# A cross-attention and routed-expert layer: the weighted sum computed turned, a tile's last MATCH_REPLACE moved behind the next tile's first MAX8

## The chip, the cores and the metric

The kernel runs on one core of one Trainium2 chip. The metric is the device time in microseconds of one execution; a profiled execution comes with it, taken by the hardware profiler, and its times are those quoted below.

## The reference

Sixteen batches of 512 tokens (64 tiles of 128) attend to a memory of 1601 rows; only the 32 best scores of a token count. Then each token goes to two of sixteen experts, and through a shared network. Cut to what matters here:

```python
q, k, v = query @ Wq.T + bq, mem @ Wk.T + bk, mem @ Wv.T + bv      # query = layernorm(x)
scores = einsum('btd,bsd->bts', q, k) / sqrt(256)
vals, idx = top_k(scores, 32)                                       # the others become -inf
ctx = einsum('bts,bsd->btd', softmax(masked_scores), v)
x = x + ctx @ Wo.T + bo
# then x = x + experts(layernorm(x)): router softmax, best 2 of 16, plus a shared network
```

The kernel folds Wq and Wk into one matrix (Aqk) and Wv and Wo into another (Cvo), so that the probabilities weigh the rows of the memory itself, and the product with Cvo follows.

## The kernel before

The span has three stages: attention with the router (about 40 to 1135 us, and a tail to 1185), the experts' tiles (to about 1420) and the shared network with the final sum. The change touches the first.

Attention is a software pipeline that is written out by hand. Each engine has a function `step(t, b, j, par)`, t the tile (0 to 63), b the batch, j = t mod 4. Two batches make the body of a hardware loop (`walk`); the first and the last ones are unrolled. In step t

- PE computes the scores of tile t (L1184, into scoreP), turns the unnormalized context att of tile t-3 (L1270) and multiplies it by Cvo (L1184, outP), turns the probabilities of tile t-2 in four groups of 128-row chunks (L1275), and sums memory rows weighed by them over 13 chunks (L1335: the probabilities are the stationary operand, 257 columns of memory stream, the last one being ones, so that it yields the softmax's denominator). An f32 product takes two passes, a transpose one.
- ACT copies the scores (L729, L732), attT (L740) and the turned probabilities (L769), takes the exponential of `rest` (L777, exp_rest) and of the scores (L782, exp_score) of tile t-1, and copies att (L805).
- DVE finds the 32 best scores of tile t in four rounds: MAX8 (L989, L1003) and MATCH_REPLACE (L997, L1007), which strikes out the eight found, in `rest`. Between them stand small operations, `beside(i)`, i = 0 to 7: i = 3 the reciprocal (L921), i = 4 the residual (L927) of tile t-3.
- POOL subtracts the two exponentials (L567), which leaves only the 32 probabilities, and does router work and scatters.

All turns go through two PSUM banks, turnP, in rotation: PE's `give` waits until ACT has read what stood there two turns before, and ACT's `take` waits for the turn. So ACT's program order also binds PE's.

Beside this run, by j: j = 0 the router for batch b-2 (xn2 turned at L1234, logits by a 512-column product with 16 output rows, copied as logitT at L749 and turned back at L1305), j = 2 the turn of the next batch's normalized rows, and j = 3 the next batch's query products (L1184, copied at L689, copy_qT) and the turns of its memory (L1227, copied at L679, copy_memT): eight turns, spread over the step by MEM_BESIDE and MEM_LATE. The memory of a batch is loaded by SP one batch ahead (L395). Buffers are double: score, rest, best, mem, memT.

Of the kernel before, what the change touches and what calls it, by code (L numbers as in the profile page):

```python
# [49 lines left out]
def xattn_moe_kernel(nc, x, ctx_1024, Wq, bq, Wk, bk, Wv, bv, Wo, bo, Wr, Wg, Wu, Wd, Sg, Su, Sd, out):  # L50
# [33 lines left out]
    TK = 2 * ROUNDS  # L84
# [3 lines left out]
    BATCH_TURNS = TPB * (NG + 1) + PREP_TURNS + DC + 2 + 1  # L88
# [4 lines left out]
    MEM_BESIDE, MEM_LATE = ((0,), (1,), (2, 3), (4, 5)), (6, 7)  # L93
# [8 lines left out]
    with ExitStack() as ctx:  # L102
# [14 lines left out]
        mem = sb("mem", [P, 2, SC, D + 1])  # L117
# [10 lines left out]
        logitT = hid[0:E, 0, :]  # L128
        att = sb("att", [P, 2, D + 1])
# [3 lines left out]
        rowc = sb("rowc", [P, 2, TPB])  # L133
        rsum = sb("rsum", [P, 2])
# [80 lines left out]
        assert E // 2 * 2 * F <= SC * (D + 1) and E // 2 * D <= DC * S  # L215
# [48 lines left out]
        s_topk = sem("topk_step")  # L264
        s_exp = sem("exps_done")
# [4 lines left out]
        s_att = sem("att_copied")  # L270
# [27 lines left out]
        s_held = {k: sem(f"held_{k}") for k in ("pool", "dve", "pe")}  # L298
# [92 lines left out]
        def _(sp):  # L391
# [3 lines left out]
            def load_mem(b, par):  # L395
                src = ctx_1024[bass.ds(b, 1), :, :]
                sp.dma_start(mem[:, par, 0:SF, 0:D],
                             src[:, 0:SF * P, :].rearrange("a (c p) d -> p (a c) d", p=P)).then_inc(s_mem[par], 16)
                sp.dma_start(mem[0:SR, par, SF, 0:D],
# [80 lines left out]
        def _(pool):  # L480
# [8 lines left out]
            nc.gpsimd.memset(mem[:, :, :, D:D + 1], 1.0).then_inc(s_const, 1)  # L489
# [8 lines left out]
            pool.wait_ge(s_const, 9)  # L498
# [148 lines left out]
        def _(act):  # L647
# [71 lines left out]
            def step(t, b, j, par):  # L719
# [777 lines left out]
```

## Time and profile before

| | us |
|---|---|
| median of 3 runs | 1662.08 (1660.39 to 1662.13) |
| profiled execution | 1660.77, its span 1659.0 |
| PE busy, whole span | 1530.6 (92%) |
| DVE busy | 1311.5 (79%) |
| ACT busy | 846.5 (51%) |
| POOL busy | 715.7 (43%) |
| mean granted TensorE clock | 0.973 of full speed |

Busy time of PE counts the time in which a matmul was under way; matmuls overlap in the pipeline, so the pitch from one group's start to the next tells more than a duration. A timeline row gives the start, the time until the group's end, how many instructions it merges, and in brackets the idle time before it with what ended that.

### The profile page before, as it was taken

The numbers are of one execution on the slowest core, as the hardware profiler recorded it, in microseconds if no ns is written. First come the engines' busy times: TensorE is split into PE (matmuls) and PEld (weight loads), VectorE is DVE, ScalarE is ACT, GpSimd is POOL, SyncE is SP. The second block draws the span as 40 slices with busy tenths as digits, with TensorE's granted clock in tenths as the row PEclk, the third lists the DMA queues.
The fourth block names the chain that finished last, engine by engine and source line by source line (L and its number), as shares of the span: only waits on it lengthen the run. The fifth ranks groups of instructions, "written<-read, shape, count | busy, mean of one in ns | idle before, by whom it ended". The sixth has DMA issues, their size and how long they took to land.

```text
span 1659.0 us, 27562 instructions
## 1 busy us (share of the span) xinstructions
PE 1530.6 (92%) x6885; PEld 1089.6 (66%) x6886; DVE 1311.5 (79%) x2247; ACT 846.5 (51%) x1561; POOL 715.7 (43%) x931
## 2 busy tenths in 40 slices
PE   6799999999999999999999999997299999989997
PEld 4466667667676666766666666665177777756664
DVE  1999999999999999989999999994344444447887
ACT  3455556565565655656556565554155555532211
POOL 3324355555455455554555545544500000036775
PEclk9899999999999999999999999998599999999999
DMA  5001102012020120201202011021654444424444
GB/s 162 0 1 53 53 13 66 26 53 79 14 65 25 52 78 13 65 26 52 78 13 65 25 52 65 14 64 34 206 158 147 146 142 140 135 86 136 140 136 146
DMA packets 111551, 125.50 MB, mean 76 GB/s; under 512 B 10295, under 2 KB 103278, under 8 KB 111470
## 3 DMA queue, kind: packets, MB, share of 16 engines
q1 hardware_dynamic: 77230, 71.08, 14.0%
q0 software_dynamic: 12352, 33.59, 6.4%
q10 hardware_dynamic: 21888, 19.93, 3.4%
q8 instruction: 29, 0.48, 0.1%
q14 instruction: 52, 0.43, 0.1%
HBM read 78.42 MB, written 46.14 MB: 75 GB/s over the span
## 4 chain that ended last, share of the span: by engine, by line
PE 82%; DVE 7%; issue 5%; ACT 3%; POOL 1%; DMA 0%; SPq 0%; DVEq 0%; ACTq 0%; POOLq 0%
PE scoreP L1184 33%; PE pvP L1335 19%; PE outP L1184 7%; PE turnP L1275 6%; PE turnP L1184 5%; PE pvP L1184 4%; PE turnP L1227 2%; DVE work L1007 2%; PE turnP L1407 2%; PE turnP L1234 2%; DVE best L1003 1%; ACT attT L740 1%; DVE work L997 1%; PE scoreP L1420 1%; DVE best L989 1%
## 5 line engine op out<-in xcount | busy, mean ns | idle before, releaser
L1335 PE MATMUL pvP<-mem,probT 128*128 128x257 f32 (+1 forms) x1664 | 405.5, 384 | 0.0
L567 POOL TENSOR_TENSOR work<-work 128x1024 f32<-128x1024 f32 (+1 forms) x128 | 220.6, 1745 | 403.8 <-ACT work L782 403.8
L1184 PE MATMUL scoreP<-memT,qT 128*128 128x512 f32 (+1 forms) x1024 | 358.5, 502 | 2.9 <-ACT work L732 1.7
L1003 DVE MAX8 best<-work 128x8 f32<-128x1601 f32 x192 | 349.8, 1822 | 9.6 <-DVE work L997 1.1
L1007 DVE MATCH_REPLACE8 work<-best,work 128x1601 f32<-128x1601 f32 x192 | 347.8, 1811 | 1.8 <-issue 1.8
L1335 PEld LDWEIGHTS pvP<-mem,probT 128*128 128x128 f32 (+1 forms) x1664 | 305.4, 192 | 52.4 <-issue 12.8
L1184 PEld LDWEIGHTS scoreP<-memT,qT 128*128 128x128 f32 x1024 | 189.9, 189 | 150.1 <-issue 123.3
L641 POOL DMA_INDIRECT work<-expert_out,gidx x128 | 126.4, 987 | 330.4 <-issue 311.0
L769 ACT ACTIVATE probT<-turnP 128x512 f32<-128x512 f32 (+1 forms) x256 | 132.4, 517 | 262.2 <-PE turnP L1275 262.2
L1275 PE MATMUL turnP<-ident,work 128*128 128x128 f32 (+1 forms) x832 | 137.7, 280 | 41.8 <-ACT attT L740 27.2
L989 DVE MAX8 best<-work 128x8 f32<-128x1601 f32 x64 | 116.3, 1817 | 53.5 <-ACT work L732 53.5
L1083 DVE SCALAR_TENSOR_TENSOR xnT<-xnT,scoreP 128x128 f32<-128x128 f32 x144 | 41.5, 288 | 142.4 <-ACT xnT L833 142.4
L558 POOL DMA_INDIRECT expert_in<-xn,slot_i x128 | 129.4, 1011 | 45.4 <-issue 31.1
L1275 PEld LDWEIGHTS turnP<-ident,work 128*128 128x128 f32 (+1 forms) x832 | 98.7, 142 | 66.5 <-ACT attT L740 41.6
L997 DVE MATCH_REPLACE8 work<-best,work 128x1601 f32<-128x1601 f32 x64 | 115.9, 1811 | 0.0
L1184 PE MATMUL scoreP<-mem,Sgu_sb 128*128 128x512 f32 x256 | 112.8, 593 | 0.8 <-ACT mem L863 0.8
L777 ACT ACTIVATE work<-work,negmax 128x1601 f32<-128x1601 f32 x64 | 103.9, 1624 | 12.6 <-DVE work L1007 10.8
L782 ACT ACTIVATE work<-work,negmax 128x1601 f32<-128x1601 f32 x64 | 103.6, 1619 | 0.0
L1184 PE MATMUL scoreP<-work,qT 128*128 x288 | 89.4, 393 | 8.3 <-issue 4.9
L1184 PE MATMUL scoreP<-mem,qT 128*128 x288 | 88.4, 390 | 0.0
L833 ACT ACTIVATE xnT<-scoreP 128x128 f32<-128x128 f32 x144 | 40.0, 278 | 94.2 <-PE scoreP L1184 94.2
L729 ACT ACTIVATE work<-scoreP,rowc 128x1024 f32<-128x1024 f32 x64 | 71.3, 1114 | 30.2 <-PE scoreP L1184 27.4
(172 smaller groups left out, 2226.8 us busy)
## 6 DMA issues: line engine op xcount, KB each, us to landing
mem<-in_ctx_dram SPq DMA_DIRECT2D x16, 1536.0 KB
mem<-expert_in SPq DMA_DIRECT2D x144, 128.0 KB, 2.0
expert_out<-work ACTq DMA_DIRECT2D x144, 128.0 KB, 1.7
res<-in_x_dram SPq DMA_DIRECT2D x16, 512.0 KB, 7.0
out_dram<-res SPq DMA_DIRECT2D x15, 512.0 KB, 3.2
expert_in<-xn,slot_i POOLq DMA_INDIRECT x128, 2.4
memT<-in_L_ffn_Wd_dram SPq DMA_DIRECT2D x2, 1024.0 KB
work<-expert_out,gidx POOLq DMA_INDIRECT x128, 2.8
```

The lines of the kernel that those rows point to most:

```text
L558: nc.gpsimd.indirect_dma_start(out=expert_in[:, :], out_offset=bass.IndirectOffsetOnAxis(ap=slot_i[:, q, n, k:k + 1], axis=0), in_=xn2[:, ...
L567: nc.gpsimd.tensor_tensor(prob[:, a:z], prob[:, a:z], rest[:, j % 2, a:z], ALU.subtract).then_inc(s_masked, 1)
L641: nc.gpsimd.indirect_dma_start(out=gath[:, h * TPB + r, k, :], out_offset=None, in_=expert_out[:, :], in_offset=bass.IndirectOffsetOnAxis( ...
L769: nc.scalar.activation(probT[0:r, g[0]:g[-1] + 1, :], src[0:r, 0:len(g) * P].rearrange("p (c n) -> p c n", n=P), ACT.Copy).then_inc(s_turn ...
L777: nc.scalar.activation(rest[:, q, :], rest[:, q, :], ACT.Exp, bias=negmax[:, q:q + 1]).then_inc(s_exp, 1)
L989: nc.vector.max(best[:, q, 0:8], score[:, q, :]).then_inc(s_topk, 1)
L997: nc.vector.match_replace(rest[:, q, :], best[:, q, 0:8], score[:, q, :], GONE).then_inc(s_topk, 1)
L1003: nc.vector.max(b8, rest[:, q, :]).then_inc(s_topk, 1)
L1007: nc.vector.match_replace(rest[:, q, :], b8, rest[:, q, :], GONE).then_inc(s_topk, 1)
L1184: mm = pe.matmul(to, lhsT, rhs, start=(n == 0), stop=(n == len(terms) - 1))
L1275: mm = pe.transpose(to[0:rows(c), n * P:(n + 1) * P], prob[:, c * P:c * P + rows(c)], ident[:])
L1335: mm = pe.matmul(pvP[:, 0:D + 1], probT[0:rows(c), c, :], mem[0:rows(c), mq, c, :], start=(c == 0), stop=(c == SC - 1))
```

## The change

It computes the weighted sum turned: the memory's chunk is the stationary operand, in two halves of 128 columns, and the turned probabilities stream (128 columns). The result comes out as attT, so the transposes of att go. Half 0 is summed where the sum stood; half 1 behind the four groups, and in j = 3 between the memory's turns, which all move there (MEM_BEHIND). The column of ones goes; the denominator is the sum of the exponentials of the 32 best scores (best_exp), accumulated by ACT. The router's logits come out token by token, as 8 products of 16 columns (two passes each), with no turn back. On DVE the fourth MATCH_REPLACE of tile t-1 stands in step t behind the first MAX8 of tile t, and has its own semaphore, s_last; ACT's exp_rest waits for it. In j = 3 exp_rest now stands ahead of the query and memory copies, and exp_score between those of the first query and the second.

```diff
--- before.py
+++ after.py
@@ -81,16 +81,17 @@
...
-    TK = 2 * ROUNDS
+    TK = 2 * ROUNDS - 1
...
-    MEM_BESIDE, MEM_LATE = ((0,), (1,), (2, 3), (4, 5)), (6, 7)
+    MEM_BEHIND = (0, 1), (2, 3, 4, 5, 6, 7)
@@ -394,9 +397,9 @@
...
-                sp.dma_start(mem[:, par, 0:SF, 0:D],
+                sp.dma_start(mem[:, par, 0:SF, :],
@@ -486,7 +489,6 @@
...
-            nc.gpsimd.memset(mem[:, :, :, D:D + 1], 1.0).then_inc(s_const, 1)
@@ -732,33 +734,19 @@
...
-                if live(t, 3, NT):
-                    src = take()
-                    if since(t, 4):
-                        act.wait_ge(s_proj, t - 3)
-                    nc.scalar.activation(attT[:], src[:, 0:D].rearrange("p (c n) -> p c n", c=DC), ACT.Copy).then_inc(s_turnread, 1)
...
-                    if j == 0 and live(b, 2, B):
...
                         if i < DC:
                             nc.scalar.activation(xn2T[:, i, :], src[:], ACT.Copy).then_inc(s_turnread, 1)
                         if i == 2:
-                            nc.scalar.activation(logitT, src[0:E, :], ACT.Copy).then_inc(s_turnread, 1)
-                        if i == 3:
                             nc.scalar.activation(logit[:], src[:, 0:TPB * E].rearrange("p (j e) -> p j e", e=E),
                                                  ACT.Copy).then_inc(s_turnread, 1)
                             signal(s_logit)
...
-                    if j == 3 and live(b, -1, B):
-                        if i < DC:
-                            copy_qT(i)
-                        for m in MEM_BESIDE[i]:
-                            copy_memT((par + 1) % 2, m)
@@ -774,6 +762,9 @@
...
                         act.wait_ge(s_topk, t * TK)
+                        nc.scalar.activation(best_exp[:], best[:, q, :], ACT.Exp, bias=negmax[:, q:q + 1],
+                                             accum_out=best_sum[:, q:q + 1]).then_inc(s_bsum, 1)
+                        act.wait_ge(s_last, t)
                         nc.scalar.activation(rest[:, q, :], rest[:, q, :], ACT.Exp, bias=negmax[:, q:q + 1]).then_inc(s_exp, 1)
@@ -787,33 +778,32 @@
...
-                    if j == 3 and i == 1:
-                        exp_rest()
+                exp_rest()
                 if j != 3:
-                    exp_rest()
                     exp_score()
                 if j == 1 and live(b, 2, B):
                     act.wait_ge(s_shift, b * 2 - 2)
                     nc.scalar.activation(rexp[:], rexp[:], ACT.Exp).then_inc(s_rexp, 1)
                 beside(NG - 1)
+                if j == 3:
+                    for i in range(DC):
+                        if live(b, -1, B):
+                            copy_qT(i)
+                            for m in MEM_BEHIND[i]:
+                                copy_memT((par + 1) % 2, m)
+                        if i == 0:
+                            exp_score()
                 if live(t, 2, NT):
                     act.wait_ge(s_pv, t - 1)
-                    if since(t, 4):
-                        act.wait_ge(s_proj, t - 3)
-                        act.wait_ge(s_rsum, t - 3)
-                    nc.scalar.activation(att[:, j % 2, :], pvP[:, 0:D + 1], ACT.Copy).then_inc(s_att, 1)
...
-                if j == 3 and live(b, -1, B):
-                    for m in MEM_LATE:
-                        copy_memT((par + 1) % 2, m)
-                if j == 3:
-                    exp_score()
@@ -910,15 +900,17 @@
...
+            def reciprocal_sum(t, j):
+                q = j % 2
+                dve.wait_ge(s_bsum, t - 1)
+                if since(t, 4):
+                    dve.wait_ge(s_res, t - 3)
+                nc.vector.reciprocal(rsum[:, q:q + 1], best_sum[:, q:q + 1]).then_inc(s_rsum, 1)
...
-                if i == 3:
-                    dve.wait_ge(s_att, t - 2)
-                    if since(t, 5):
-                        dve.wait_ge(s_res, t - 4)
-                    nc.vector.reciprocal(rsum[:, q:q + 1], att[:, q, D:D + 1]).then_inc(s_rsum, 1)
@@ -967,6 +959,12 @@
...
+            def last_replace(t, q):
+                dve.wait_ge(s_topk, t * TK + TK)
+                dve.sem_inc(s_held["dve"], 1)
+                nc.vector.match_replace(rest[:, q, :], best[:, q, 8 * ROUNDS - 8:8 * ROUNDS], rest[:, q, :], GONE).then_inc(s_last, 1)
@@ -978,6 +976,8 @@
...
+                    if i == 3 and live(t, 2, NT):
+                        reciprocal_sum(t, j)
@@ -985,9 +985,15 @@
...
+                    if since(t, 2):
+                        dve.wait_ge(s_bsum, t - 1)
                     dve.sem_inc(s_held["dve"], 1)
                     nc.vector.max(best[:, q, 0:8], score[:, q, :]).then_inc(s_topk, 1)
                     beside(0)
+                if live(t, 1, NT):
+                    last_replace(t - 1, (j - 1) % 2)
+                if live(t, 0, NT):
                     if since(t, 2):
                         dve.wait_ge(s_exp, t * 2 - 2)
@@ -1002,9 +1008,10 @@
                         dve.sem_inc(s_held["dve"], 1)
                         nc.vector.max(b8, rest[:, q, :]).then_inc(s_topk, 1)
                         beside(2 * n)
-                        dve.wait_ge(s_topk, k0 + 2 * n + 1)
-                        dve.sem_inc(s_held["dve"], 1)
-                        nc.vector.match_replace(rest[:, q, :], b8, rest[:, q, :], GONE).then_inc(s_topk, 1)
+                        if n < ROUNDS - 1:
+                            dve.wait_ge(s_topk, k0 + 2 * n + 1)
+                            dve.sem_inc(s_held["dve"], 1)
+                            nc.vector.match_replace(rest[:, q, :], b8, rest[:, q, :], GONE).then_inc(s_topk, 1)
                         beside(2 * n + 1)
                 else:
                     for i in range(2 * ROUNDS):
@@ -1262,19 +1269,18 @@
...
-                if live(t, 3, NT):
-                    pe.wait_ge(s_att, t - 2)
-                    to = give()
-                    attT_copied = turn.now()
-                    for c in range(DC):
-                        mm = pe.transpose(to[:, c * P:(c + 1) * P], att[:, (j - 3) % 2, c * P:(c + 1) * P], ident[:])
-                    mm.then_inc(s_turn, 1)
...
+                def weigh(h, chunks, mq):
+                    for c in chunks:
+                        mm = pe.matmul(pvP[:, h * P:(h + 1) * P], mem[0:rows(c), mq, c, h * P:(h + 1) * P],
+                                       probT[0:rows(c), c, :], start=(c == 0), stop=(c == SC - 1))
+                    return mm
@@ -1295,32 +1301,22 @@
...
-                            product(give(marks["xn2T"])[0:E, :], [(Wr_sb[:, k, :], xn2T[:, k, :]) for k in range(DC)]).then_inc(s_turn, 1)
-                            marks["logitT"] = turn.now()
-                        if i == 3:
-                            to = give(marks["logitT"])
-                            pe.sem_inc(s_held["pe"], 1)
+                            to = give(marks["xn2T"])
                             for n in range(TPB):
-                                mm = pe.transpose(to[:, n * E:(n + 1) * E], logitT[:, n * P:(n + 1) * P], ident[0:E, 0:E])
+                                mm = product(to[:, n * E:(n + 1) * E],
+                                             [(xn2T[:, k, n * P:(n + 1) * P], Wr_sb[:, k, :]) for k in range(DC)])
                             mm.then_inc(s_turn, 1)
...
-                    if j == 3 and live(b, -1, B):
-                        if i < DC:
-                            query(i)
-                        for m in MEM_BESIDE[i]:
-                            turn_mem(b + 1, (par + 1) % 2, m)
...
-                    pe.wait_ge(s_turnread, attT_copied)
...
                     product(outP[:, 0:D], [(attT[:, k, :], Cvo[:, k, :]) for k in range(DC)]).then_inc(s_proj, 1)
@@ -1331,17 +1327,24 @@
...
                 for i, g in enumerate(GROUPS):
                     if live(t, 2, NT):
                         pe.wait_ge(s_turnread, copied[i])
-                        for c in g:
-                            mm = pe.matmul(pvP[:, 0:D + 1], probT[0:rows(c), c, :], mem[0:rows(c), mq, c, :],
-                                           start=(c == 0), stop=(c == SC - 1))
-                        if i == NG - 1:
-                            mm.then_inc(s_pv, 1)
+                        weigh(0, g, mq)
                         if i + 2 < NG:
                             if i == 0:
                                 pe.wait_ge(s_masked, t * 2 - 2)
                             copied.append(turn_prob(GROUPS[i + 2]))
                     beside(i)
+                done = 0
+                if j == 3 and live(b, -1, B):
+                    for i in range(DC):
+                        query(i)
+                        for m in MEM_BEHIND[i]:
+                            turn_mem(b + 1, (par + 1) % 2, m)
+                            if done < SC - 2:
+                                weigh(1, range(done, done + 2), mq)
+                                done += 2
+                if live(t, 2, NT):
+                    weigh(1, range(done, SC), mq).then_inc(s_pv, 1)
@@ -1354,9 +1357,6 @@
...
-                if j == 3 and live(b, -1, B):
-                    for m in MEM_LATE:
-                        turn_mem(b + 1, (par + 1) % 2, m)
```

## Rows read from the trace of the kernel before

**Rows 1.** Windows, one batch: length; busy PE, PEld, DVE, ACT, POOL; clock; DMA; GB/s:

```profile
653.69:722.80 69.11, 66.74 (x306) 47.52 (x306) 64.80 (x92) 41.43 (x66) 36.45 (x49) 1.00 0.14 47
```

**Rows 2.** Timeline of PE, steps j = 3 (end), 0, 1, 2:

```profile
639.93 1.88 PE L1184 MATMUL turnP<-xnT,Aqk 128*128 128x512 f32 x4
...
641.65 0.60 PE L1227 MATMUL turnP<-ident,mem 128*128 128x128 f32 x4
...
647.14 5.62 PE L1184 MATMUL scoreP<-memT,qT 128*128 128x512 f32 x16
...
664.94 5.65 PE L1184 MATMUL scoreP<-memT,qT 128*128 128x512 f32 x16
...
670.65 0.60 PE L1275 MATMUL turnP<-ident,work 128*128 128x128 f32 x4
...
671.70 0.66 PE L1275 MATMUL turnP<-ident,work 128*128 128x128 f32 x4 [0.45 <-ACT attT L740]
...
673.06 1.90 PE L1335 MATMUL pvP<-mem,probT 128*128 128x257 f32 x8
...
674.80 0.60 PE L1275 MATMUL turnP<-ident,work 128*128 128x128 f32 x4
...
675.23 1.91 PE L1335 MATMUL pvP<-mem,probT 128*128 128x257 f32 x8
...
679.26 5.54 PE L1184 MATMUL scoreP<-memT,qT 128*128 128x512 f32 x16
...
694.74 5.60 PE L1184 MATMUL scoreP<-memT,qT 128*128 128x512 f32 x16
```

**Rows 3.** Timeline of DVE, the same batch:

```profile
653.69 1.83 DVE L989 MAX8 best<-work 128x8 f32<-128x1601 f32 x1 [1.80 <-ACT work L732]
...
667.82 0.25 DVE L950 MAX8 rtop<-logit 128x8 f32<-128x16 f32 x2 [1.21 <-ACTq L658]
...
672.19 1.81 DVE L989 MAX8 best<-work 128x8 f32<-128x1601 f32 x1
...
688.32 1.81 DVE L989 MAX8 best<-work 128x8 f32<-128x1601 f32 x1
...
698.09 0.47 DVE L927 SCALAR_TENSOR_TENSOR res<-outP,rsum,res 128x256 f32 x1
...
704.37 1.82 DVE L989 MAX8 best<-work 128x8 f32<-128x1601 f32 x1
```

**Rows 4.** Timeline of ACT, the first tiles and step j = 3:

```profile
56.56 1.63 ACT L777 ACTIVATE work<-work,negmax 128x1601 f32<-128x1601 f32 x1 [10.49 <-DVE work L1007]
...
710.90 0.69 ACT L689 ACTIVATE qT<-turnP,a_bias 128x512 f32<-128x512 f32 x1 [1.45 <-PE turnP L1184]
...
711.97 1.63 ACT L777 ACTIVATE work<-work,negmax 128x1601 f32<-128x1601 f32 x1
...
713.51 1.09 ACT L679 ACTIVATE memT<-turnP 128x512 f32<-128x512 f32 x2
```

**Rows 5.** Timeline of PE, setup and tail:

```profile
12.83 1.40 PE L1184 MATMUL pvP<-bcols,work 128*128 128x1 f32 x12
...
21.20 1.07 PE L1234 MATMUL turnP<-ident,xn 128*128 128x128 f32 x8 [2.79 <-ACT xn L699]
...
23.07 5.21 PE L1184 MATMUL turnP<-xnT,Aqk 128*128 128x512 f32 x8 [0.80 <-ACT xnT L683]
...
1146.86 0.69 PE L1270 MATMUL turnP<-ident,att 128*128 128x128 f32 x2 [3.25 <-ACT att L805]
```

**Rows 6.** Windows of PE alone, tail: length; busy; clock; DMA; GB/s:

```profile
1129.00:1130.00 1.00, 0.11 (x1) 0.50 0.00 0
...
1144.00:1146.00 2.00, 0.00 (x0) 0.93 0.00 0
```

**Rows 7.** Timeline of DVE, first MAX8 of batches 2 and 15:

```profile
169.79 1.82 DVE L989 MAX8 best<-work 128x8 f32<-128x1601 f32 x1
...
1068.82 1.83 DVE L989 MAX8 best<-work 128x8 f32<-128x1601 f32 x1 [1.76 <-ACT work L732]
```

More of the change, by code:

```diff
@@ L116, in xattn_moe_kernel @@
         res = sb("res", [P, NT, D])
-        mem = sb("mem", [P, 2, SC, D + 1])
+        mem = sb("mem", [P, 2, SC, D])
         memT = sb("memT", [P, 2, DC, SP])
@@ L127, in xattn_moe_kernel @@
         hid = sb("hid", [P, FC, T])
-        logitT = hid[0:E, 0, :]
-        att = sb("att", [P, 2, D + 1])
         attT = sb("attT", [P, DC, P])
@@ L133, in xattn_moe_kernel @@
         rowc = sb("rowc", [P, 2, TPB])
+        best_exp = sb("best_exp", [P, 8 * ROUNDS])
+        best_sum = sb("best_sum", [P, 2])
         rsum = sb("rsum", [P, 2])
@@ L212, in reuse @@
             return of[:, at[0] - n:at[0]]
-        assert E // 2 * 2 * F <= SC * (D + 1) and E // 2 * D <= DC * S
+        assert E // 2 * 2 * F <= SC * D and E // 2 * D <= DC * S
         Wgu1_sb = reuse(flat_mem, E * 2 * F).rearrange("p (e f) -> p e f", e=E)
@@ L264, in xattn_moe_kernel @@
         s_topk = sem("topk_step")
+        s_last = sem("last_eight_replaced")
         s_exp = sem("exps_done")
@@ L269, in xattn_moe_kernel @@
         s_pv = sem("pv_done")
-        s_att = sem("att_copied")
+        s_bsum = sem("best_exps_summed")
+        s_att = sem("attT_copied")
         s_proj = sem("proj_done")
@@ L296, in xattn_moe_kernel @@
         s_scat = [sem(f"rows_scattered{i}") for i in range(2)]
-        s_held = {k: sem(f"held_{k}") for k in ("pool", "dve", "pe")}
+        s_held = {k: sem(f"held_{k}") for k in ("pool", "dve")}
         s_count = sem("counts_summed")
@@ L734, in step @@
                                          bias=rowc[:, par, j:j + 1]).then_inc(s_score, 1)
-                if live(t, 3, NT):
-                    src = take()
-                    if since(t, 4):
-                        act.wait_ge(s_proj, t - 3)
-                    nc.scalar.activation(attT[:], src[:, 0:D].rearrange("p (c n) -> p c n", c=DC), ACT.Copy).then_inc(s_turnread, 1)
                 def beside(i):
-                    if j == 0 and live(b, 2, B):
+                    if j == 0 and i <= DC and live(b, 2, B):
                         src = take()
@@ L798, in step @@
                 beside(NG - 1)
+                if j == 3:
[6 more added lines that the diff above has]
+                            exp_score()
                 if live(t, 2, NT):
                     act.wait_ge(s_pv, t - 1)
-                    if since(t, 4):
-                        act.wait_ge(s_proj, t - 3)
-                        act.wait_ge(s_rsum, t - 3)
-                    nc.scalar.activation(att[:, j % 2, :], pvP[:, 0:D + 1], ACT.Copy).then_inc(s_att, 1)
+                    if since(t, 3):
+                        act.wait_ge(s_proj, t - 2)
+                    nc.scalar.activation(attT[:], pvP[:, 0:D].rearrange("p (c n) -> p c n", c=DC), ACT.Copy).then_inc(s_att, 1)
                 if j == 2 and live(b, 2, B):
@@ L901, in meanvar1 @@
                     nc.vector.bn_aggr(meanvar[:, n, :], stats[:, n, :]).then_inc(s_ln, 1)
-            dve.wait_ge(s_const, 11)
+            dve.wait_ge(s_const, 10)
             dve.wait_ge(s_bcol, 2)
@@ L1172, in _ @@
         def _(pe):
-            pe.wait_ge(s_const, 11)
+            pe.wait_ge(s_const, 10)
             pe.wait_ge(s_small, 16 * 8)
@@ L1322, in step @@
                 if live(t, 3, NT):
-                    pe.wait_ge(s_turnread, attT_copied)
+                    pe.wait_ge(s_att, t - 2)
                     if since(t, 4):
```

6 lines of the change are left out of this document (3 added, 3 removed).

## The prediction

> **What bounds the kernel now.** I read one batch of the attention stage first, since it fills the span from 40 to 1135 us. In 69.1 us TensorE is busy 66.7 and VectorE 64.8 [rows 1], so two engines are nearly full and a gain on one ends soon at the other. The timelines tell which is ahead. VectorE works without a gap from its MAX8 at 653.69 until the next batch, save 1.80 us ahead of that MAX8 (it waits for ScalarE's score copy) and 1.21 us ahead of the router's MAX8 [rows 3]. TensorE waits for nobody but ScalarE, once a tile, at the second turn of the probabilities, because the attT copy stands ahead on ScalarE (0.45 us idle at 671.70) [rows 2]. So TensorE sets the pace, 69.19 us a batch ((1068.82 - 653.69) / 6) [rows 3, 7]. VectorE alone would need 69.1 - 1.8 - 1.2 = 66.1: that is all a faster TensorE can win, some 3 us in 69.
>
> **TensorE after the change.** A pass over 257 columns is given every 0.2175 us (8 in 1.74, 673.06 to 674.80), a transpose of 128 columns every 0.109 (4 in 0.43) [rows 2]. The weighted sum is 26 passes a tile today, 5.66 us. Turned, it is 52 passes of 128 columns, each with a weight load of its own. No such pass is in the trace. Bounds: 0.105 to 0.117, from the 12 one-column passes of the setup, which show little but the load (1.40 us in all) [rows 5]; upwards, a load shown for 0.19 us (a group's mean for f32 loads) that hid nothing. I take 0.109, the transposes' pitch, as they too carry a fresh 128x128 load each and stream 128 columns: 5.67 us, so no change. What goes: the two att transposes (0.22 a tile) and the stall behind them (670.65 to 671.70 is 1.05 for work of 0.435, so 0.615) [rows 2]. The router's 4 passes, 4 transposes and the copy between (about 2.3 us a batch) become 16 passes, 1.7 us. Steps j = 0, 1, 2 take 17.80, 14.32 and 15.48 us now [rows 2]; after it 16.0, 13.4 and 14.7. Step j = 3 is what remains of 69.2, 21.6; without stalls it holds scores 5.46, probability turns 1.42, output product 0.87, sum 5.67, two query products 3.44 (1.72 each) and 26 memory transposes 2.75: 19.6. In all 63.7 us, below VectorE's 66: VectorE becomes the bound, if nothing else comes.
>
> **VectorE.** It issues the same instructions. The last MATCH_REPLACE now fills the bubbles behind MAX8 (0.05 to 0.1 a tile), and the router's logits come before its turn, which takes the 1.21 us away. From the first MAX8 of j = 0 to that of j = 3: 17.29 + 16.13 + 16.05 = 49.5 [rows 3], I take 49.3. Added on ScalarE: a 32-column exponential a tile, removed: attT and logitT copies; it is busy 60% and both are hidden. The wait for that exponential ahead of MAX8 belongs to the tile two before and is long over. The memset and the 257th column cost nothing on any path; SP's loads are the same bytes, a batch ahead.
>
> **The new wait.** rest's exponential needs the last MATCH_REPLACE, which now stands behind the next tile's first MAX8. So it can't start before that MAX8's start + 1.72 + 0.08 (value load) + 1.81 + 0.04 (from VectorE to ScalarE, as at 56.56) = 3.65 us [rows 3, 4]. In j = 0, 1, 2 the chain from there (two exponentials 3.1, attT 0.3, row normalizing up to 2.1, score copies 1.9) ends 11 us behind the MAX8, for 16 to 17 until the next: covered. In j = 3 it isn't. ScalarE now has exp_rest ahead of the copy of the first query product, and all eight memory turns behind both; today that exponential stands between them and finds its input long done (711.97) [rows 4]. PE may turn memory piece 1 only when the query copy has freed its bank: 3.65 + 1.54 + 0.69 + 0.05 = 5.93 us behind the MAX8. Behind that point stand the turn (0.50 after a stall), five pairs of turn and sum (5 x 0.435 and 4 x 0.435), the second query (1.72), the short turns with their copy wait (about 0.7) and the last chunk (0.22): 7.07. Then the next batch's scores start, and its MAX8 6.55 later (647.14 to 653.69) [rows 2, 3]. So from MAX8 of j = 3 to MAX8 of j = 0: 5.93 + 7.07 + 6.55 = 19.55, where VectorE needs 16.5 and where it takes 18.4 today.
>
> **The sum without the clock.** Period 49.3 + 19.55 = 68.85, for 69.19. First two batches: today VectorE paces both (169.79 is without a wait) [rows 7]; each gains 3.3 us of detour less 0.7 of bubbles, +5.2. The next 13 batches, 899.0 today, take 895.1: -3.9. In the last one nothing of memory is turned and the logit wait goes: -2. The tail loses att's round over two engines, in three steps of 0.8 to 1: -3 (an estimate from the stall of rows 2). Total -3.7 on the profiled execution's 1660.77: 1657.1. The median of the runs stands 1.3 above it, so 1658.4.
>
> **The clock.** TensorE has now slack of 68.85 - 63.7 = 5 us a batch, and it lies in j = 3. The output product waits for the residual, which moves one MATCH_REPLACE later on VectorE: MAX8 of j = 2 + 10.24 + 1.81 + 0.1 = 12.15 [rows 3], about 1.5 us of stall. From there to memory turn 1 TensorE has 6.85 us of work, arriving at 19.0, and may go on at 16.0 + 5.93 = 21.9. So it stands still 2.9 us, whatever the sum above. In this trace idle stretches of such length are followed by half clock (1.2 GHz for 2.4). Behind 2.79 us idle, eight 512-column passes took 5.21 us where four take 1.88 and four more would add 1.72: 1.61 lost [rows 2, 5]. In the 3.25 us idle ahead of 1146.86 the grant begins to fall, and at 1129, behind another such stretch, it is 0.50 [rows 5, 6]. Stalls of half a microsecond leave it at 1.00 [rows 1, 2]. The time lost lies on the path that I just summed, ahead of the next scores. Bounds: nothing (no batch falls) and 1.61 in each of 15 batches, 24 us. I take 1.2, three quarters, since most stretches of this length should fall and a part of the half-clock time may pass in the stall: +18. **Forecast** 1658.4 + 18 = 1676.
>
> **A rule against the change.** The one-column and transpose rows put a load-and-stream pair at 0.11 us. The Trainium skill's page "TensorE: Matmul & The Clock Gate", section "Back-to-back issue gap", has it that in a stream of weight loads and matmuls the spacing is set by both: about 81 ns at 128 columns, where an isolated gap is 56. As a ratio, 1.45, on my 0.109 this would be 0.158 (an estimate from that page). The transposes of this trace, which are such a stream, don't agree.
>
> **Rivals.**
> 1. The clock stays at 2.4 GHz: 1658, from 1651 to 1665. For it: 2.9 us is the shortest stretch with a fall, and that one had little work around it. Against: both cases near it fell. 25%.
> 2. The passes don't reach 0.109, because load and stream of equal length don't overlap fully. TensorE's own 63.7 grows by 208 passes a batch times the excess and meets today's 69.19 at 0.135 us a pass. At 0.155 it needs 73.3 a batch, 4.1 more than today: 1662 + 16 x 4.1 = 1728, slower. The setup's 12 passes speak against it. 9%. The Trainium skill's page "TensorE: Matmul & The Clock Gate" would have it so by the ratio above.
> 3. The exponential doesn't hold the query copy up, as VectorE runs closer than I reckon, and VectorE alone sets the pace: 65.6 a batch, 1662 - 16 x 3.4 = 1608. The order of ScalarE's queue speaks against it. 6%.
> 4. Forecast, half clock in most batches: 1664 to 1690. 60%.
>
> **How the numbers follow.** 0.2% is 3.3 us, about what a measurement of this kernel can tell. Faster (below 1658.8): all of 3 and half of 1, with 0.02 of others, 0.21. Same: the rest of 1 and the lower edge of 4, 0.17. Slower: 0.62. The range must leave out 3 and most of 2: 1652 to 1692.
>
> **What would show it.** In a batch of the changed kernel: a stall of TensorE of about 3 us ahead of a memory turn in j = 3, released by the query copy; ScalarE's exp_rest there released by VectorE's MATCH_REPLACE; a granted clock of 0.5 just behind; passes of the sum every 0.11 us; no wait ahead of the probability turns; VectorE's only gap, 3 us, ahead of MAX8 of j = 0. If the grant stays 1.00, rival 1; if the sum takes over 7 us a tile, rival 2; if no stall at all, rival 3.

## The result, and the profile after

| | before | after |
|---|---|---|
| median of the runs | 1662.08 us (7 runs) | 1671.84 us (7 runs) |
| profiled execution, its span | 1660.77, 1659.0 | 1670.72, 1668.9 |
| PE busy | 1530.6 | 1506.9 |
| DVE busy | 1311.5 | 1299.0 |
| mean granted TensorE clock | 0.973 | 0.968 |

The ratio of after to before is 1.0066, with a 95% interval of 1.0046 to 1.0086: slower by 0.7%, 9.8 us, where I forecast 14 (1676). The sign and the range hold. The largest term of the 9.8 us is one that the forecast doesn't have, though, and the term that it counted on is all but missing from this profile: that the total came near is luck.

First VectorE, two batches in a row (timeline of DVE after; it answers to [rows 3]): the first MAX8 of the first batch, MAX8 of its j = 2 and j = 3 with the moved MATCH_REPLACE behind it, and the first MAX8 of the two batches that follow. Under it ScalarE's exp_rest of that j = 3, released by the moved MATCH_REPLACE (timeline of ACT):

```profile
597.13 1.83 DVE L992 MAX8 best<-work 128x8 f32<-128x1601 f32 x1 [10.16 <-ACT work L734]
...
630.16 1.81 DVE L992 MAX8 best<-work 128x8 f32<-128x1601 f32 x1
...
646.05 1.80 DVE L992 MAX8 best<-work 128x8 f32<-128x1601 f32 x1
...
647.83 1.82 DVE L966 MATCH_REPLACE8 work<-best,work 128x1601 f32<-128x1601 f32 x1
...
665.54 1.83 DVE L992 MAX8 best<-work 128x8 f32<-128x1601 f32 x1 [3.54 <-ACT work L734]
...
740.39 1.83 DVE L992 MAX8 best<-work 128x8 f32<-128x1601 f32 x1 [9.99 <-ACT work L734]
```

```profile
649.68 1.63 ACT L768 ACTIVATE work<-work,negmax 128x1601 f32<-128x1601 f32 x1 [3.17 <-DVE work L966]
```

The windows of these two batches (length; busy PE, PEld, DVE, ACT, POOL; clock; DMA; GB/s), as in [rows 1]:

```profile
597.13:665.54 68.41, 64.89 (x412) 52.15 (x411) 64.13 (x93) 41.66 (x70) 34.41 (x47) 1.00 0.14 42
665.54:740.39 74.85, 67.41 (x412) 53.13 (x411) 64.11 (x93) 41.76 (x70) 38.45 (x52) 0.95 0.16 50
```

Nine of the batches from 2 to 14 take 68.4 to 68.5 us; the other four, 5, 7, 9 and 11, take 74.5 to 75.1. Batches 5, 7, 9 and 11 are the ones behind which TensorE's hardware loop (two batches a pass, batches 4 to 13) jumps back. Second, TensorE in step j = 3 of both (timeline of PE):

```profile
642.35 1.10 PE L1191 MATMUL outP<-Cvo,attT 128*128 128x256 f32 x4 [0.90 <-DVE res L919]
643.29 1.05 PE L1281 MATMUL pvP<-probT,mem 128*128 128x128 f32 x8
644.18 0.60 PE L1275 MATMUL turnP<-ident,work 128*128 128x128 f32 x4
...
651.93 0.66 PE L1234 MATMUL turnP<-ident,mem 128*128 128x128 f32 x4 [2.44 <-ACT qT L691]
652.43 0.61 PE L1281 MATMUL pvP<-probT,mem 128*128 128x128 f32 x4
652.88 1.88 PE L1191 MATMUL turnP<-xnT,Aqk 128*128 128x512 f32 x4
...
731.59 7.79 PE L1191 MATMUL scoreP<-memT,qT 128*128 128x512 f32 x16 [3.98 <-issue]
```

The stall that I forecast is there in each batch: 2.44 us here, ahead of memory turn 1, ended by ScalarE's query copy. Behind it four 512-column passes take 1.88 us, which is full clock [rows 2]. The other stall, 3.98 us ahead of the next batch's scores, waits for no engine ("issue": nothing that the profile shows), and behind it sixteen passes take 7.79 us in place of 5.6 [rows 2]. Windows around it (same columns):

```profile
728.00:729.00 1.00, 0.00 (x0) 0.00 (x0) 1.00 (x3) 1.00 (x4) 0.78 (x1) 1.00 0.11 16
729.00:730.00 1.00, 0.00 (x0) 0.00 (x0) 1.00 (x1) 0.99 (x3) 0.00 (x0) 0.55 0.03 8
730.00:732.00 2.00, 0.41 (x1) 0.42 (x2) 0.40 (x3) 0.00 (x0) 0.52 (x2) 0.50 0.03 8
...
734.00:736.00 2.00, 2.00 (x4) 0.70 (x3) 0.00 (x0) 0.00 (x0) 1.39 (x3) 0.52 0.28 96
736.00:738.00 2.00, 2.00 (x8) 1.11 (x7) 0.00 (x0) 0.37 (x1) 0.56 (x1) 1.00 0.29 100
```

The grant is at 1.2 GHz from 729 to 736. Third, the waits, 300 to 1080 us (in total, times, longest):

```profile
PE turnP L1234 <- ACT qT L691: 26.8, 11, 2.4
PE scoreP L1191 <- issue: 16.5, 4, 4.3
PE outP L1191 <- DVE res L919: 9.6, 11, 0.9
```

and the instruction queue of the page, which held 29 packets and 0.48 MB in the same section of the page of before:

```profile
q8 instruction: 71, 1.16, 0.3%
```

So four times 4.1 us of standing still, and the rest of each 6.1 to 6.7 us at half clock: 25.8 us in all (74.48 + 75.02 + 74.85 + 75.05 - 4 x 68.4).

The instruction count that goes with this comes from the two programs: TensorE's loop body is 1337 instructions before and 1743 after, waits and the like included (a transpose is two, an f32 product four). The windows of one batch count 306 matmuls and 306 weight loads before [rows 1] and 412 and 411 after, so 1224 and 1646 of them in a body of two batches. The 52 short passes a tile in place of 26 long ones did that. My first theory from here: (a) the loop's end costs some 6 us a time since the body grew; (b) ScalarE's order in j = 3, exp_rest ahead of the query copy, costs the 2.4 us stall and makes the batch 68.4; (c) the clock may fall behind that stall.

### The profile page after: what moved, and what is told of

The parts are those of the page before. It is cut to its first block, busy times and chain, and to the rows that moved or that the text cites. A ratio compares the mean times of both kernels' runs of the same rounds, so it can differ in the third digit from the quotient of the medians.

```text
span 1668.9 us, 30720 instructions
## 1 busy us (share of the span) xinstructions
PE 1506.9 (90%) x8549; PEld 1165.3 (70%) x8550; DVE 1299.0 (78%) x2247; ACT 845.9 (51%) x1609; POOL 715.2 (43%) x930
## 4 chain that ended last, share of the span: by engine, by line
PE 52%; issue 26%; DVE 16%; ACT 3%; POOL 2%; DVEq 1%; DMA 1%; SPq 0%; ACTq 0%; POOLq 0%
PE scoreP L1191 24%; PE pvP L1281 7%; PE outP L1191 4%; PE pvP L1191 4%; DVE work L1003 4%; DVE work L966 4%; PE turnP L1191 4%; PE turnP L1234 3%; DVE work L1014 3%; PE turnP L1407 2%; DVE best L1009 2%; PE turnP L1275 1%; POOL expert_in L560 1%; PE scoreP L1420 1%; PE turnP L1436 1%
## 5 line engine op out<-in xcount | busy, mean ns | idle before, releaser
L1281 PE MATMUL pvP<-probT,mem 128*128 128x128 f32 (+1 forms) x3328 | 427.9, 277 | 0.0
L1281 PEld LDWEIGHTS pvP<-probT,mem 128*128 128x128 f32 (+1 forms) x3328 | 406.0, 193 | 3.8 <-ACT probT L757 0.2
L1191 PE MATMUL scoreP<-memT,qT 128*128 128x512 f32 (+1 forms) x1024 | 364.4, 508 | 18.2 <-issue 16.5
L757 ACT ACTIVATE probT<-turnP 128x512 f32<-128x512 f32 (+1 forms) x256 | 124.7, 514 | 138.1 <-PE turnP L1275 138.1
L1275 PE MATMUL turnP<-ident,work 128*128 128x128 f32 (+1 forms) x832 | 124.2, 276 | 20.2 <-POOL work L569 20.2
L1234 PE MATMUL turnP<-ident,mem 128*128 128x128 f32 (+1 forms) x416 | 67.6, 277 | 42.2 <-ACT qT L691 38.4
```

Source lines behind the costliest of these rows:

```text
L757: nc.scalar.activation(probT[0:r, g[0]:g[-1] + 1, :], src[0:r, 0:len(g) * P].rearrange("p (c n) -> p c n", n=P), ACT.Copy).then_inc(s_turn ...
L1191: mm = pe.matmul(to, lhsT, rhs, start=(n == 0), stop=(n == len(terms) - 1))
L1234: mm = pe.transpose(to[:, n * P:n * P + rows(c)], mem[0:rows(c), q, c, h * P:(h + 1) * P], ident[0:rows(c), 0:rows(c)])
L1275: mm = pe.transpose(to[0:rows(c), n * P:(n + 1) * P], prob[:, c * P:c * P + rows(c)], ident[:])
L1281: mm = pe.matmul(pvP[:, h * P:(h + 1) * P], mem[0:rows(c), mq, c, h * P:(h + 1) * P], probT[0:rows(c), c, :], start=(c == 0), stop=(c == S ...
```

## The experiments

**e1: TensorE's program written out, nothing else changed (after).**

```diff
+        def unrolled(eng, step, turn=None):
+            for t in range(NT + 2 * TPB):
+                step(t, t // TPB, t % TPB, t // TPB % 2)
...
-            walk(pe, step, turn)
+            unrolled(pe, step, turn)
```

> The changed kernel, with TensorE's program alone written out over all 64 tiles instead of the hardware loop over two batches; the other engines keep their loops. Theory (the gap is TensorE's own, at the end of its loop body, which has grown from 1337 to 1743 instructions, fetched anew when it jumps back): the four gaps of about 4 us ahead of the scores at 731.6 and its like vanish, with the half clock behind them; all 15 batches take 68.4 us, and the time falls by 4 x 6.4 = 26 us to 1646. Rival (the gap is a wait for scores, copies or data that the profile doesn't name): it stays, 1672.

Measured: 1656.8 us, ratio to before 0.9967 [0.9948, 0.9985]; its profiled execution is the shortest of its runs, 1648.17. The waits for "issue" ahead of scoreP are gone and all four batches are at 68.5 or, for one, at 70.04. In that one the clock fell behind the 2.43 us stall (timeline of PE, then windows):

```profile
572.23 0.66 PE L1238 MATMUL turnP<-ident,mem 128*128 128x128 f32 x4 [2.43 <-ACT qT L695]
...
573.17 3.26 PE L1195 MATMUL turnP<-xnT,Aqk 128*128 128x512 f32 x4
```

```profile
573.00:574.00 1.00, 1.00 (x6) 0.70 (x5) 0.85 (x2) 1.00 (x2) 0.92 (x2) 0.76 0.00 0
574.00:576.00 2.00, 2.00 (x3) 0.57 (x3) 1.92 (x4) 1.05 (x1) 1.54 (x6) 0.50 0.00 0
```

What follows: the loop's end is a cost of its own. The median, 1656.8, misses the 1646 of the theory and stands 8.6 us above the profile. (c) would explain it, if more such falls come in the other executions: the mean granted clock is 0.974 in the shortest of the ten (1648.17) and 0.965 in the longest (1663.53). e11 tests it batch by batch.

**e2: the MATCH_REPLACE back in its own tile (after otherwise).**

```diff
-                if live(t, 1, NT):
-                    last_replace(t - 1, (j - 1) % 2)
...
+                        else:
+                            last_replace(t, q)
```

> The changed kernel with the fourth MATCH_REPLACE back in its own tile; ScalarE's order and the turned sum stay. Theory (the moved MATCH_REPLACE holds up exp_rest, and so the first query copy and memory turn 1 in j = 3): the 2.4 us stall ahead of memory turn 1 vanishes, from MAX8 of j = 3 to MAX8 of j = 0 it is 16.3 to 17 us instead of 19.5 where no loop ends, and the batch 66 instead of 68.4. The loop's gaps remain, but VectorE covers a part. 1671.8 - 15 x 2.4, plus or minus the cover: 1620 to 1640. Rival (the order on ScalarE alone costs it, exp_rest's 1.5 us ahead of the query copy, not its lateness): 19.5 becomes 18.5 at best, 1655 to 1665.

Measured: 1635.46 us, ratio 0.9832 [0.9806, 0.9857]. ScalarE's exp_rest in j = 3 starts earlier against the queries, and TensorE's stall for the query copy shrinks from 2.44 to between 0.52 and 0.89 from the second batch on (timeline of PE, one of them):

```profile
631.72 0.66 PE L1233 MATMUL turnP<-ident,mem 128*128 128x128 f32 x4 [0.52 <-ACT qT L691]
```

Batches take 65.6 to 65.9, those with the loop's end 70.9 to 71.9. What follows: the change without the move is worth 1.7%, with its loop ends still in it; on top of it the move of one VectorE instruction costs 36 us (1671.84 - 1635.46), 2.8 a batch where no loop ends.

**e3: the move kept, exp_rest of j = 3 put behind the first query and memory copies on ScalarE, exp_score behind all of them.**

```diff
-                exp_rest()
                 if j != 3:
+                    exp_rest()
                     exp_score()
...
                         if i == 0:
+                            exp_rest()
+                        else:
                             exp_score()
```

> The changed kernel; in j = 3 ScalarE takes exp_rest behind the copies of the first query product and of memory turns 0 and 1, and exp_score behind all of them. The MATCH_REPLACE stays moved. Theory: the stall goes as in the run with it moved back, and VectorE keeps the filled bubbles: 65.5 to 66 a batch, 1615 to 1635. Rival (the wait moves on to the second query's copy, which then stands behind exp_rest): memory turn 3 stalls instead, the batch stays near 68, 1665 to 1672.

Measured: 1637.87 us, ratio 0.9856 [0.9832, 0.9880]. Batches take 66.0, those with the loop's end 71.2 to 72.8. The query copy now follows its product, and exp_rest finds its input ready (timeline of ACT):

```profile
625.06 0.69 ACT L691 ACTIVATE qT<-turnP,a_bias 128x512 f32<-128x512 f32 x1 [2.56 <-PE turnP L1193]
...
627.29 1.62 ACT L768 ACTIVATE work<-work,negmax 128x1601 f32<-128x1601 f32 x1
```

What follows: the 2.4 us take both, the moved instruction and exp_rest ahead of the query copy. To undo either one is enough, here the order on ScalarE, in e2 the move.

**e4: the move alone, on the kernel before.** The same `last_replace` with its semaphore, in before.

> The kernel before, with the MATCH_REPLACE move alone (semaphore and place as in the change), its sum and its order in j = 3 untouched. Theory (the move costs only through the order on ScalarE): exp_rest in j = 3 started 7.6 us behind the MAX8 there and may start at 3.65, so nothing waits; TensorE stays the bound: 1658 to 1662. Rival (the later exponential costs by itself, in the chain to the subtraction and the probability turns): TensorE stalls ahead of the probability turns, over 1668.

Measured: 1658.93 us, ratio 0.9988 [0.9973, 1.0003]; batches of 69.05 and 69.45 as before, since TensorE still sets the pace; only the first batch is shorter in its profile, 61.5 for 64.8. Over the runs the interval holds 1: no gain and no loss is shown there.

**e5: e3 and e1 together.**

> e3 (the 12 exps of the tile's rest in j=3 behind the first copies of the queries and the memory, the MATCH_REPLACE still moved) with TensorE's own program written out, which e1 did to the change alone. Theory (two separate costs, one from ScalarE's order in the last turn, one from TensorE's loop end): each batch takes the 66.0 us that e3 shows in batches without the loop's end, and the four batches of 71.2 to 72.8 lose their 5.2 to 6.8 us: 1637.9 - 4 x 5.9 = about 1614, 2.9% below the kernel before. There is no long stall of TensorE in j=3, so the clock doesn't fall in mid-batch. Rival (one cause behind both): with the stalls at the loop's end gone the time in which they let ScalarE and VectorE catch up is gone too, and each batch is longer: above 1625.

Measured: 1614.7 us, ratio 0.9729 [0.9713, 0.9745], the best kernel of the study. Batches take 66.0 to 66.7. One of them in a window, and its step j = 3 on TensorE, where from the second batch on nothing waits for the query copy any more:

```profile
565.64:631.65 66.01, 64.64 (x410) 51.74 (x409) 64.12 (x93) 40.75 (x69) 36.12 (x49) 1.00 0.16 50
```

```profile
616.96 0.60 PE L1240 MATMUL turnP<-ident,mem 128*128 128x128 f32 x4
617.40 0.61 PE L1287 MATMUL pvP<-probT,mem 128*128 128x128 f32 x4
617.91 0.66 PE L1240 MATMUL turnP<-ident,mem 128*128 128x128 f32 x4
...
625.14 5.55 PE L1197 MATMUL scoreP<-memT,qT 128*128 128x512 f32 x16
```

Two separate costs were to give 1614, from e3's time less the excess of its four loop-end batches, and they do. As differences of medians they don't add up: 57.1 us together (1671.84 - 1614.7), 15.0 (e1) and 34.0 (e3) apart. The 8 us between are near the 8.6 by which e1's median stands above its profile: in e1 the stall in j = 3 remains and the clock can fall behind it, in e5 it is gone. That this is the whole of the difference is not shown.

**e6: TensorE's program written out in the kernel before** (e1's edit).

> The kernel before with TensorE's own program written out, as e1 has it. Theory (the stall at the loop's end comes with the loop body of 1743 instructions that the change makes; at the 1337 of before the loop's end costs only its 0.4 to 0.7 us of idle time at four places): 0 to 3 us less than before, 1659 to 1662. Rival (any end of TensorE's loop costs the 6 us, and before has it too, hidden in its steps): about 25 us less, 1637.

Measured: 1657.62 us, ratio 0.9981 [0.9972, 0.9991]: 3.8 us less than the 1661.45 of before beside it, just over the 0 to 3 expected. The batches from 3 to 14 take 68.95, so the loop itself cost before 0.1 in one batch and 0.5 in the next. The rival, a gain of 25 us, falls: the loop's end was cheap as long as the body was short.

**e7, e9, e10: the kernel before with a longer loop body.** One-column matmuls that nobody reads, 13, 6 or 9 of them a turn, in TensorE's loop only; one execution each, read from its batches.

```diff
+                    if not isinstance(t, int):
+                        for _ in range(13):
+                            pe.matmul(outP[0:1, 2 * D - 1:2 * D], ident[:, 0:1], ones[:, 0:1], start=True, stop=True)
```

> The kernel before with 13 matmuls of one column (some 52 instructions) ahead of the output product in each turn of TensorE's loop only, so that its body grows from 1337 to about 1753 instructions, ten more than the change's. Nothing else changes. Theory (length of the loop's body decides): a stall of about 4 us ends in scoreP's products behind each of the four loop ends, with TensorE at half clock for some us behind it, 5 to 7 us a time, and packets on the instruction queue rise from 29 to about 70. Beside that the 13 matmuls cost some 0.1 us each at most, in the path, 5 us a batch and up to 50 in all; so it is read from the batches: those with the loop's end 5 to 7 us longer than those without. Rival (something that the change itself does at the loop's end, its order of work): the batches with and without the loop's end stay within 1 us of each other.

> e7 with 6 one-column matmuls a turn in place of 13: TensorE's loop body holds some 1529 instructions, between the 1337 of before (no stall of over a microsecond at the jump back) and the 1743 of the change (4 us idle). Read from the batches that end with the loop's jump (5, 7, 9 and 11) against those that don't (6, 8, 10 and 12). Theory (the body's length decides by a threshold): either the full 5 to 7 us or under 1 us, and packets on the instruction queue near 66 or near 29 with it. Rival (the stall grows with the length in proportion, from nothing at 1337): 2.5 to 3.5 us, half of e7's.

> e7 with 9 one-column matmuls a turn: a loop body of some 1625 instructions. Theory (threshold between 1337 and 1743): the full 5 to 7 us or under 1 us, which with e9 narrows where the threshold lies. Rival (in proportion): 3.5 to 4.5 us.

| kernel | body, instructions | packets on the instruction queue | batch without the loop's end | with it | difference |
|---|---|---|---|---|---|
| before | 1337 | 29 | 69.05 | 69.45 | 0.4 |
| e9, 6 matmuls | 1529 | 29 | 71.31 | 71.70 | 0.4 |
| e10, 9 matmuls | 1625 | 66 | 71.91 | 77.8 to 78.2 | 5.9 to 6.3 |
| e7, 13 matmuls | 1753 | 66 | 72.8 | 78.1 to 79.4 | 5.3 to 6.7 |
| after | 1743 | 71 | 68.41 | 74.5 to 75.1 | 6.1 to 6.7 |

(The matmuls cost 2.3 to 3.7 us a batch in the path, within the 5 that e7's expectation allowed, so the times, 1717.73, 1680.89 and 1717.35 us, say little by themselves.) At the loop's end, timeline of PE in e9:

```profile
586.74 5.64 PE L1184 MATMUL scoreP<-memT,qT 128*128 128x512 f32 x16 [0.29 <-ACT memT L679]
```

in e10, which has three matmuls a turn more:

```profile
603.29 8.07 PE L1184 MATMUL scoreP<-memT,qT 128*128 128x512 f32 x16 [3.40 <-issue]
```

and in e7:

```profile
602.40 7.08 PE L1184 MATMUL scoreP<-memT,qT 128*128 128x512 f32 x16 [3.94 <-issue]
```

What follows: this is not the change's order of work; the kernel before does the same once its body is long enough. It is a threshold, between 1529 and 1625 instructions, and not a cost in proportion. (The profile's totals bear the steps out: e9, e10 and e7 run 960, 1440 and 2080 instructions more than before, which is 24, 36 and 52 in each of 40 turns.) The packets rise at the same point, from 29 to 66, though the body grows by only 96 instructions from e9 to e10: it looks as if instructions were fetched again that weren't below that length. That this fetching at the jump is what TensorE stands still for is argued from that, not seen. The Trainium skill's page "Runtime: NRT & Kernel Launch", section "Instruction fetch mechanics", describes that cost: a taken branch whose target isn't in the window at hand forces a fetch, and the engine stalls. It gives TensorE's buffer as 2048 instructions, by which all five bodies would fit, and the window at hand as two blocks of 256 instructions, by which none would; in these runs the limit lies between.

**e8, e12, e11: how often the clock falls.** e8 and e12 are e1 with one or two more copies of the first query product by ScalarE, into a scratch buffer, ahead of the real one in j = 3. e11 is e1 once more.

```diff
+                for _ in range(again):
+                    nc.scalar.activation(hid[:, _ % 2, :], src[:], ACT.Identity, scale=SCALE, bias=a_bias[:, c:c + 1])
```

> e1 (the change with TensorE's program written out) with one more copy of 0.6 us by ScalarE ahead of the first query copy in j=3, so that TensorE's stall there grows from 2.4 to about 3.0 us. e1's profile shows the clock fall behind one such stall of fifteen, costing 1.6 us there. Theory (a longer stall brings the clock down more often): 15 x 0.6 = 9 us for the copy itself, 1657, and a fall behind more of the fifteen stalls, 1.6 us each, up to 1680 if behind all. Rival (the fall there is chance and has nothing to do with the stall's length): one or two falls as before, about 1657 to 1660.

> e8 with two extra copies by ScalarE ahead of the first query copy in j=3: TensorE's stall there is about 3.65 us, against 3.0 in e8 (six falls of the clock in fifteen batches, 1663.5 us) and 2.4 in e1 (one fall). Theory (a longer stall brings the clock down more often): 1646.6 + 18 us for the copies = 1665 and more than six falls at 1.6 us or more, 1676 to 1690. Rival (how often it falls doesn't depend on the length between 2.4 and 3.7 us): one to seven falls, 1666 to 1676.

> The kernel of e1 once more, unchanged, for another profiled execution of it. e1's profile had one fall of the clock behind the stall of 2.4 us in j=3 (1648.17 us), and the median of its timed runs was 8.6 us above it. Theory (the fall comes behind some of the fifteen stalls and costs 1.6 us each time; that is what spreads e1's runs): the profile's time less 1646.6 us, by 1.6, is the number of batches of about 70 us, with the others at 68.4; about 1655 us with five of them. Rival (the runs differ by something else): one or none of 70 us, and a time over 1652 comes from longer batches throughout or from the ends.

| kernel | time, us | stall of TensorE in j = 3 | batches 1 to 14 with the clock at 0.50 behind it |
|---|---|---|---|
| after (profiled) | 1670.72 | 2.44 | 0 |
| e1 (profiled) | 1648.17 | 2.43 | 1 |
| e11 | 1658.84 | 2.43 | 8 |
| e8 | 1663.47 | 3.01 | 5 |
| e12 | 1682.68 | 3.59 | 10 |

Batch 0, with a stall of 4.34 us or more, has the fall in all five. A fall in e11, windows of one batch:

```profile
712.00:713.00 1.00, 0.00 (x0) 0.00 (x0) 1.00 (x1) 1.00 (x1) 1.00 (x1) 1.00 0.00 0
713.00:714.00 1.00, 0.00 (x0) 0.00 (x0) 0.85 (x2) 1.00 (x3) 0.92 (x2) 0.86 0.00 0
714.00:715.00 1.00, 0.93 (x5) 0.94 (x6) 1.00 (x1) 0.50 (x2) 1.00 (x1) 0.50 0.00 0
715.00:716.00 1.00, 1.00 (x6) 1.00 (x6) 0.85 (x3) 0.78 (x2) 0.84 (x3) 0.50 0.00 0
716.00:717.00 1.00, 1.00 (x3) 0.48 (x2) 1.00 (x1) 1.00 (x1) 0.84 (x3) 0.50 0.06 16
```

What follows: the same program with the same stall shows one fall in one execution and eight in another, and its time goes with them: eight batches at 69.9 to 70.0, six at 67.6 to 68.5. Seven falls more at 1.55 us are 10.9 us; the two times differ by 10.7, so the falls account for it. In e1's timed executions the lower granted clocks beside the longer times point the same way. e12 lies where the theory of a longer stall has it, but four of its batches stand still for 3.59 us and keep the full clock, one of them here (timeline of PE; the passes take 1.88):

```profile
520.88 0.66 PE L1240 MATMUL turnP<-ident,mem 128*128 128x128 f32 x4 [3.59 <-ACT qT L697]
...
521.81 1.88 PE L1197 MATMUL turnP<-xnT,Aqk 128*128 128x512 f32 x4
```

and e8 has fewer falls than e11 with a shorter stall. Nor are the falls of e12 scattered. From batch 2 on they repeat, one batch without and three with a fall, and the fall comes later behind the stall in each of the three. Windows that begin at the end of the stall in the first two of them, and a microsecond behind it in the third and in the batch without (batches 7 to 10):

```profile
590.44:591.44 1.00, 1.00 (x6) 1.00 (x7) 0.85 (x3) 0.59 (x2) 0.92 (x2) 0.68 0.00 0
...
661.73:662.73 1.00, 1.00 (x8) 1.00 (x9) 0.85 (x3) 0.74 (x2) 0.92 (x2) 0.88 0.00 0
...
733.99:734.99 1.00, 1.00 (x3) 0.47 (x3) 1.00 (x1) 1.00 (x2) 0.78 (x3) 0.59 0.00 0
...
805.18:806.18 1.00, 1.00 (x4) 0.52 (x4) 1.00 (x1) 1.00 (x2) 0.79 (x3) 1.00 0.00 0
```

The four batches before them show 0.69, 0.88, 0.59 and 1.00 in the same order (from 307.11, 378.42, 450.68 and 521.88). With the same stall and the same work around it, what differs from batch to batch is when the stall comes. So its place in time seems to count, and not chance batch by batch; the runs don't show how. With one profiled execution of each, whether the length matters between 2.4 and 3.6 us stays open; that it doesn't decide alone is plain.

## Why the prediction was right, and where it was wrong

By parts of the profiled execution, the forecast's term and what the profile of after shows in its place:

| part | forecast | measured |
|---|---|---|
| first two batches | +5.2 | +4.3 (134.4 for 130.1) |
| batches 2 to 14, without the loop's ends | -3.9 | -9.7 (889.4 for 899.0) |
| last batch, up to its fourth tile | -2 | -2.8 (48.1 for 50.8) |
| tail of attention | -3 | -4.9 |
| the stages behind, and the start | 0 | -2.9 |
| clock behind the stall in j = 3 | +18 | in one batch of fifteen, part of the +4.3 |
| TensorE's loop ends | none | +25.8 |
| sum | +14.3 | +9.8 |

**The new wait: right.** exp_rest waits for the moved MATCH_REPLACE and holds the query copy up. From MAX8 of j = 3 to MAX8 of j = 0 I reckoned 19.55 us; it is 19.48. exp_rest starts at 649.68, 3.63 us behind that MAX8 (3.65 reckoned), released by the moved MATCH_REPLACE. e2 and e3 undo it in two ways, and both bring a batch from 68.4 to about 66.

**The turned sum: right.** Eight passes take 0.89 us (643.29 to 644.18), 0.1115 each against 0.109. Rival 2 falls; e5 shows TensorE busy 64.64 us a batch against my 63.7. The probability turns no longer wait.

**VectorE: slightly mis-sized.** From j = 0 to j = 3 it takes 48.92, not 49.3, which makes the period 68.4 where I had 68.85: 5.9 us over 13 batches. The tail (from the last tile's first MAX8 to the experts' ranking product on TensorE, 62.3 us for 67.3) and the last batch gave 2.7 us more than my estimate. The 2.7 us behind the tail are gained in the experts' stage, which the change doesn't touch: over the 160 us from 20 us behind that ranking product on, the mean grant is 0.96 to 0.97 in the profile of before and 1.00 in that of after. One reading of the forecast was off: the window of [rows 1] ends at 722.80, the batch's successor begins at 723.14, so j = 3 took 18.8 us there and not 18.4. No term of the sum used it.

**The stall: right, sized a bit too long.** 2.44 us for 2.9. The output product starts 12.19 us behind MAX8 of j = 2 (12.15 reckoned), though TensorE had waited only 0.90 for it and not 1.5. From there to the stall is 7.1 us of work where I had 6.85 (642.35 to 649.49), and MAX8 of j = 3 comes 15.9 and not 16.0 behind the one before.

**The clock: the step that failed.** "I take 1.2, three quarters, since most stretches of this length should fall" is how the +18 came about. In the profile of after one of fifteen did, the first batch's, whose stall is 4.35 us (the other fourteen stand still for 2.1 to 2.4). The price of a fall was right, 1.55 us measured for the 1.61 that I read; how often it comes was not. For the same 2.43 us stall e1 and e11 show it in one and in eight of fourteen batches, and after's profile in none. The rows that I took it from had more idle time beside them, 0.80 us behind the 2.79 [rows 5], where in j = 3 TensorE is busy on both sides of the stall; that this is the reason is not shown. The +18 should have been a bound, and not a term. The forecast's total held by luck, because another cost, which it didn't have, came in its place: without the loop's ends the profiled execution of after would have been at 1670.7 - 25.8 = 1645, near e1's 1648 and below the low end of my range.

**What was missing: the loop's body.** I counted passes and weight loads for their time and never for their number in the program. The profile of before doesn't show what happens at a longer body; but the loop was there to be read, and doubling the passes of the sum made its body a third longer. No rival of mine covered it.

**The rivals.** Rival 1 (the clock stays, 1658) describes j = 3 in the profile of after, but its time is too high by what the sum without the clock missed. Half clock in many batches, as in the forecast, and in next to none, as in rival 1, turned out to be two executions of one program, e11 and e1. Rival 3 (no hold-up, 1608) is what e5 builds on purpose, at 1614.7, with 66.0 a batch where I reckoned 65.6.

## What to carry to other kernels

An edit that trades few long instructions for many short ones in a hardware loop is to be costed by the loop's length too: count the body's instructions, and look at the packets on the instruction queue and at the waits for "issue" on the batch that ends the loop. When a wait is moved to another instruction, list what that engine has queued behind it in each step of the pipeline; here three of four steps covered it and the fourth, with the query copy behind it, paid 2.4 us, and a small change of ScalarE's order took that back. And whether the clock falls behind a stall of 2 to 4 us differs from execution to execution (none, one and eight of fourteen batches here), so it is to be carried as a range.

## What the runs showed of the hardware

- TensorE's jump back cost 0.4 us with a body of 1337 or 1529 instructions, and 5.2 to 6.8 us with 1625 to 1753 (after, e2, e3, e7, e10): 3.2 to 4.3 us of standing still, and then some 2 us lost at 1.2 GHz, as the grant falls in the stall (0.55 and 0.50 from 729 on in after). The packets on the instruction queue rise from 29 to 66 or 71 at the same point.
- A program written out in full has no such stall, though it too has more packets on the instruction queue than the 29 of before (61 in e1, 48 in e6): the packets alone don't cost the time, the jump has to be there.
- 128-column f32 passes with a weight load of their own run at 0.112 us each over 36 in a row (684.68 to 688.70 in after). By the ratio on the Trainium skill's page "TensorE: Matmul & The Clock Gate", section "Back-to-back issue gap", put on the transposes' 0.109, they would take 0.158, an estimate; the trace doesn't agree. The 0.109 is already the pitch of a stream of loads and matmuls, so this speaks against putting the ratio on it, and not against the page's two figures.
- Granted clock behind equal stalls of TensorE differs from batch to batch and from execution to execution: it falls in none, 1 and 8 of 14 batches behind 2.1 to 2.4 us, in 5 behind 3.01, in 10 behind 3.59, there in a pattern that repeats every four batches.
